# Weights per pair of quads, kept rows and rotation tables inside the MLP stage, in a two-layer model kernel

**Profiler page.** The page is one execution under the profiler, slowest core; times in us unless marked ns, Lnnn a source line. Parts: engine busy times, 40 slices in busy tenths (PEclk is TensorE's granted clock), DMA queues, the critical chain, the costliest instruction groups (busy, mean ns, idle before and its releaser), DMA issues. The chain is left out here.

```text
span 6280.2 us, 172165 instructions
## 1 busy us (share of the span) xinstructions
PE 5088.8 (81%) x62372; PEld 3018.0 (48%) x62372; DVE 4814.6 (77%) x8259; ACT 3339.4 (53%) x4888; POOL 3326.7 (53%) x3129
## 2 busy tenths in 40 slices
PE   6999999999999985886867966999967758887880
PEld 2444444444444333564655634666645546666440
DVE  5999999999999984897965355677759928888334
ACT  4666666666666653555741212444447627777440
POOL 4444454444444313665634573555547728877673
PEclk9999999999999997998979976999979959999995
DMA  1111111111111122221123641000011112222443
GB/s 47 51 45 51 48 47 47 49 44 50 47 48 48 43 58 77 54 56 35 43 69 89 141 118 44 17 17 18 14 29 38 32 52 64 62 63 56 154 141 108
DMA packets 610383, 363.38 MB, mean 58 GB/s; under 512 B 66217, under 2 KB 586732, under 8 KB 609772
## 3 DMA queue, kind: packets, MB, share of 16 engines
q1 hardware_dynamic: 588572, 328.56, 18.7%
q0 software_dynamic: 11648, 21.26, 1.8%
q10 hardware_dynamic: 9552, 5.58, 0.3%
HBM read 200.28 MB, written 66.85 MB: 43 GB/s over the span
## 5 line engine op out<-in xcount | busy, mean ns | idle before, releaser
L1409 ACT ACTIVATE mb_dA<-ps,mb_a_neg 128x1024 f32<-128x1024 f32 x1008 | 1124.1, 1115 | 788.6 <-PE ps L1167 787.8
L1845 DVE TENSOR_TENSOR mb_m<-mb_dA,ps 128x704 f32<-128x704 f32 x1008 | 892.7, 886 | 32.2
L1852 DVE TENSOR_TENSOR ps<-mb_m,ps 128x704 f32<-128x704 f32 x992 | 880.5, 888 | 0.1
L1150 PE MATMUL ps<-mb_m,mb_ident 128*32 128x320 f32 x7936 | 740.8, 445 | 7.2
L1199 PE MATMUL ps<-mb_m,mb_cz 128*32 128x256 f32 x8064 | 622.3, 380 | 31.2 <-issue 14.4
L1839 DVE TENSOR_TENSOR mb_m<-mb_dA,ps 128x320 f32<-128x320 f32 x1008 | 484.6, 481 | 84.8 <-PE ps L1150 65.9
L1182 PE MATMUL ps<-mb_ur,mb_bl 64*128 64x256 bf16 x4032 | 387.9, 271 | 49.5 <-DVE mb_m L1845 42.7
L1199 PEld LDWEIGHTS ps<-mb_m,mb_cz 128*32 128x32 f32 x8064 | 255.3, 110 | 324.0 <-issue 51.0
L1167 PE MATMUL ps<-mb_ur,mb_sel 64*128 64x256 bf16 x4032 | 396.3, 275 | 17.8 <-DMA mb_ur<-mb_pc 12.4
L1705 POOL TENSOR_TENSOR mb_ys<-mb_ys,mb_cbu 128x256 f32<-128x256 f32 x64 | 46.9, 733 | 531.5 <-ACT mb_ys L1506 530.6
L1167 PEld LDWEIGHTS ps<-mb_ur,mb_sel 64*128 64x128 bf16 x4032 | 114.9, 94 | 375.8 <-issue 251.2
(11 more groups left out here) (507 smaller groups left out, 13224.1 us busy)
## 6 DMA issues: line engine op xcount, KB each, us to landing
mb_ur<-mb_pc SPq DMA_DIRECT2D x768, 64.0 KB
mb_bl<-mb_pc SPq DMA_DIRECT2D x576, 64.0 KB
ef_w<-in_ef_w SPq DMA_DIRECT2D x35, 515.5 KB
mx_w<-in_mx_w SPq DMA_DIRECT2D x39, 384.0 KB
moe_made<-mx_y SPq DMA_DIRECT2D x39, 256.0 KB, 2.4
ea_wqk<-in_ea_wqk SPq DMA_DIRECT2D x70, 129.0 KB
ea_wvo<-in_ea_wvo SPq DMA_DIRECT2D x70, 128.5 KB, 2.2
ea_x<-hidden SPq DMA_DIRECT2D x280, 32.0 KB, 2.0
```

The source lines that it names most:

```text
L1150: mm = nc.tensor.matmul(out[c:c + 32], weights[:, c:c + 32], moving, start=start, stop=stop, skip_group_check=not grouped)
L1409: nc.scalar.activation(dA[:, t % RING].rearrange("p (g n) -> p g n", g=2), ps[:, DT:DT + 2, :], ACT.Exp, scale=a_neg[:, 0:1]).then_inc(dA_ ...
L1845: nc.vector.tensor_tensor(m[:, t % RING, DVE_PART], dA[:, t % RING, DVE_PART], state(u, t - 1, DVE_PART), ALU.mult).then_inc(md_ready.sem, 1)
L1852: nc.vector.tensor_tensor(h, m[:, t % RING, DVE_PART], h, ALU.add).then_inc(hd_ready.sem, 1)
```

**Old kernel.**

| what | value |
| --- | --- |
| time, median of 3 runs | 6274.42 us (6267.34 to 6280.37) |
| the profiled execution's own time | 6281.87 us |
| its span | 6280.2 us |
| TensorE, VectorE, ScalarE, GpSimd busy | 5088.8, 4814.6, 3339.4, 3326.7 us |
| VectorE busy between 5300 and 5400 us (routed attention) | 89.08 us |
| VectorE busy between 2350 and 2400 us (MLP) | 34.93 us |
| granted TensorE clock between 5050 and 5150 us (routing) | 0.50 of full |
| products of a 128x32 by a 128x320 tile (Mamba, line 1150) | 7936, busy 740.8 us in all |
| copy of 128x512 from PSUM on ScalarE (MLP, line 2145) | 0.67 us |
| stores of the combining stage (line 3887) | 16, issued from 6155.3 to 6274.0 us |

**Reference program.**

```python
# rotation in the first cross attention: pos is (B, S)
ang = pos.astype(jnp.float32)[:, None, :, None] * inv_freq
cos, sin = (jnp.cos(ang), jnp.sin(ang))
...
# masked cross attention of layer 1
score = score * mask
score = jnp.where(score == 0, jnp.float32(NEG_INF), score)
...
# last stage of layer 1: two of four encoder experts for each batch
gate_logits = x.mean(axis=1) @ gate_w.T + gate_b
_, top_idx = jax.lax.top_k(gate_logits, K)
gate_weights = jax.nn.softmax(gate_logits, axis=-1)
...
    o = jnp.einsum('bhqk,bhkd->bhqd', attn, v).transpose(0, 2, 1, 3).reshape(b, s, d)
    o = o @ ow.T + ob
    x = _layernorm(x + o, n1w, n1b)
    ff = jax.nn.relu(x @ l1w.T + l1b) @ l2w.T + l2b
    return _layernorm(x + ff, n2w, n2b)
...
return jnp.einsum('be,ebsd->bsd', gate_weights * mask, expert_outs)
```

**Modification.** In routed attention the expert's weights are fetched once for a pair of quads; the bias bo is a part of the same tile as wqk (the host lays it out repeated over 128 rows), and there are two buffers instead of four. Masked attention stores its rows a second time, into an SBUF tensor that stays; routing and combining read x from there. Routing sums each batch with wide products and picks the sums with narrow ones. Combining gathers four chunks deep instead of two. The rotation tables are computed in the MLP stage, loaded by three DMAs and stored by two.

```diff
+    def pair_signal(self, name, per=1):
+
+        first, second = (self.semaphore(f"{name}{u}") for u in range(2))
+        return SlotSignal([first, first, second, second], per)
...
-        WS = 4 if plan else 1
-        wqk = st.sb("wqk", [128, WS, 258])
+        WS = 2 if plan else 1
+        wqk = st.sb("wqk", [128, WS, 386 if plan else 258])
...
-            bo = st.sb("bo", [128, WS, 128])
+            bo = wqk[:, :, 258:386] if plan else st.sb("bo", [128, 1, 128])
...
-        wl_loaded = st.slot_signal("wl_loaded", 2, slots=4)
-        wt_loaded = st.slot_signal("wt_loaded", 1, slots=4)
+        wl_loaded = st.pair_signal("wl_loaded")
+        wt_loaded = st.pair_signal("wt_loaded")
...
         def slot(u):
 
-            return u if plan else 0
+            return u // 2 if plan else 0
...
                         fetch(i, u)
-
-                        sp.wait_ge(qk_taken.sem, qk_taken.at(i - 4))
-                        sp.sem_inc(passed.sem, 1)
-                        e = look_up(experts, i, 3)
-                        sp.dma_start(wqk[:, u], w["wqk"][bass.ds(e, 1)].rearrange("a p n -> p (a n)")).then_inc(
-                            wl_loaded.of(u), 16)
-                        sp.dma_start(bo[:, u], w["bo"][bass.ds(e, 1)].to_broadcast([128, 128])).then_inc(wl_loaded.of(u), 16)
...
+                def weights_in(i, u):
+
+                    sp.wait_ge(qk_taken.sem, qk_taken.at(i - 3))
+                    sp.wait_ge(biased.sem, biased.at(i - 3))
+                    sp.sem_inc(passed.sem, 1)
+                    e = look_up(experts, i, 3)
+                    sp.dma_start(wqk[:, slot(u)], w["wqk"][bass.ds(e, 1)].rearrange("a p n -> p (a n)")).then_inc(
+                        wl_loaded.of(u), 16)
+
+                def weights_out(i, u):
+
+                    sp.wait_ge(scaled.sem, scaled.at(i - 3))
+                    sp.sem_inc(passed.sem, 1)
+                    e = look_up(experts, i, 3)
+                    sp.dma_start(wvo[:, slot(u)], w["wvo"][bass.ds(e, 1)].rearrange("a p n -> p (a n)")).then_inc(
+                        wt_loaded.of(u), 16)
...
                 def late(i, u):
 
-                    if plan:
-                        sp.wait_ge(scaled.sem, scaled.at(i - 4))
-                        sp.sem_inc(passed.sem, 1)
-                        e = look_up(experts, i, 3)
-                        sp.dma_start(wvo[:, u], w["wvo"][bass.ds(e, 1)].rearrange("a p n -> p (a n)")).then_inc(
-                            wt_loaded.of(u), 16)
...
+                    if kept is not None:
+                        sp.dma_start(kept[:, bass.ds(2 * i, 2)], y[:, u]).then_inc(y_stored.of(u), 16)
...
                     store(k, u)
                     if mask is None and live(k + 4):
                         late(k + 4, u)
+                    if plan and u % 2 and live(k + 3):
+                        weights_out(k + 3, (u + 3) % 4)
                     if live(k + 8):
                         lead(k + 8, u)
+                    if plan and u % 2 and live(k + 7):
+                        weights_in(k + 7, (u + 3) % 4)
...
+                lead(1, 1)
+                sp.dma_start(freq[:], dram["rope_freq"]).then_inc(pos_loaded.sem, 16)
+                sp.dma_start(sign[:], dram["rope_sign"]).then_inc(pos_loaded.sem, 16)
+                pos = dram["pos"]
+                sp.dma_start(pos_i[:], bass.AP(pos.tensor, pos.offset, [[N, PARTS], [0, 8], [1, N]])).then_inc(
+                    pos_loaded.sem, 16)
...
+                    if k == CHUNKS - 4:
+                        sp.wait_ge(sine.sem, sine.at(0, 1))
+                        sp.wait_ge(signed.sem, signed.at(0))
+                        for z in range(2):
+                            table = bass.AP(tables[z].tensor, tables[z].offset, [[N, PARTS], [B * S, 8], [1, N]])
+                            sp.dma_start(table, turned[:, z]).then_inc(turns_stored.sem, 16)
+                sp.wait_ge(turns_stored.sem, turns_stored.at(0))
...
+                def sine_of(z):
+
+                    act.wait_ge(reduced.sem, reduced.at(0, 7 * z + 9))
+                    nc.scalar.activation(turned[:, z], turned[:, z], ACT.Sin).then_inc(sine.sem, 1)
 
                 def scale(i, u):
                     act.wait_ge(rstd_ready.sem, rstd_ready.at(i))
@@ -2170,6 +2154,8 @@
                         scale_x(j + 2, two)
                     if live(j):
                         silu(j, 1)
+                    if isinstance(j, int) and j in (1, 3):
+                        sine_of(j // 2)
...
+                def reduce_angle(first, last):
+
+                    for n in range(first, last):
+                        if n == 0:
+                            dve.wait_ge(pos_loaded.sem, pos_loaded.at(0))
+                        else:
+                            dve.wait_ge(reduced.sem, reduced.at(0, n))
+                        z, m = (n - 2) // 7, (n - 2) % 7
+                        if n == 0:
+                            ins = nc.vector.tensor_copy(angle[:], pos_i[:])
+                        elif n == 1:
+                            ins = nc.vector.tensor_scalar(angle[:], angle[:], freq[:, 0:1], None, ALU.mult)
...
+                def give_sign():
+                    dve.wait_ge(sine.sem, sine.at(0))
+                    nc.vector.tensor_scalar(turned[:, 1], turned[:, 1], sign[:, 0:1], None, ALU.mult).then_inc(signed.sem, 1)
...
+                    if isinstance(j, int) and -2 <= j < 3:
+                        reduce_angle((0, 4, 8, 11, 14, 16)[j + 2], (0, 4, 8, 11, 14, 16)[j + 3])
+                    if isinstance(j, int) and j == HI:
+                        give_sign()
...
-                n = TILES // PARTS
-                for k in range(PARTS):
-                    sp.dma_start(x[:, n * k:n * k + n], x_in[n * k:n * k + n].rearrange("t p d -> p t d")).then_inc(
-                        x_loaded[k].sem, 16)
...
-                for t in range(TILES):
-                    if t % (TILES // PARTS) == 0:
-                        k = t // (TILES // PARTS)
-                        pe.wait_ge(x_loaded[k].sem, x_loaded[k].at(0))
-                    mm = nc.tensor.matmul(ps[:, 0, 2 * t:2 * t + 2], x[:, t], average[:], start=True, stop=True)
...
+                for r in range(4):
+                    for c in range(4):
+                        mm = nc.tensor.matmul(ps[32 * c:32 * c + 32, r, :], average[:], x[:, 16 * r + c:16 * r + 16:4, :],
+                                              start=True, stop=True)
+                    mm.then_inc(sum_done.sem, 1)
+                for r in range(4):
+                    pe.wait_ge(sum_taken.sem, sum_taken.at(0, r + 1))
+                    for t in range(4):
+                        n = 8 * (4 * r + t)
+                        mm = nc.tensor.matmul(ps[:, 4, n:n + 8], sums[:, r, 128 * t:128 * t + 128], pick[:], start=True,
+                                              stop=True)
...
+                for r in range(4):
+                    act.wait_ge(sum_done.sem, sum_done.at(0, r + 1))
+                    nc.scalar.copy(sums[:, r], ps[:, r, :]).then_inc(sum_taken.sem, 1)
...
-        part = [st.sb(f"part{r}", [128, 2, 4, 128]) for r in range(2)]
+        part = [st.sb(f"part{r}", [128, DEEP, 4, 128]) for r in range(2)]
...
-            eng.wait_ge(added.sem, added.at(i - 2))
+            eng.wait_ge(added.sem, added.at(i - DEEP))
...
-                    sp.dma_start(x[:, u], tiles_of(x_in, i, 4)).then_inc(loaded[0].of(u), 16)
...
-                load(0, 0)
-                load(1, 1)
-                with looped(nc, sp, 0, CHUNKS // 2 - 1) as r:
-                    for u in range(2):
-                        load(2 * r + (u + 2), u)
-                        store(2 * r + u, u)
-                for u in range(2):
-                    store(CHUNKS - 2 + u, u)
+                for u in range(3):
+                    load(u, u)
+                with looped(nc, sp, 0, CHUNKS // DEEP - 1) as r:
+                    for u in range(DEEP):
+                        load(DEEP * r + (u + 3), (u + 3) % DEEP)
+                        store(DEEP * r + u, u)
+                load(CHUNKS - 1, 3)
+                for u in range(DEEP):
+                    store(CHUNKS - DEEP + u, u)
...
+                for u in range(DEEP):
                     gather(act, "act", u, u, 1, range(6), loaded[1].of(u))
-                with looped(nc, act, 1, CHUNKS // 2) as r:
-                    for u in range(2):
-                        gather(act, "act", 2 * r + u, u, 1, range(6), loaded[1].of(u))
+                with looped(nc, act, 1, CHUNKS // DEEP) as r:
+                    for u in range(DEEP):
+                        gather(act, "act", DEEP * r + u, u, 1, range(6), loaded[1].of(u))
...
-                for u in range(2):
+                for u in range(3):
                     fetch(u, u)
-                with looped(nc, pool, 0, CHUNKS // 2 - 1) as r:
-                    for u in range(2):
-                        scale(2 * r + u)
```

(108 more changed lines are left out.)

30 lines of the change are left out of this document (12 added, 18 removed).

**Estimate beforehand.** The prediction took each of four places to be bounded by something other than the engines' arithmetic. Tables -26, routing -20, routed attention about -33, combining -5 and masked attention 0 to 1 summed to -83: 6191 us, between 6166 and 6218.

**After the run.** The edit saved 1.1% of the run time.

The changed kernel takes 6203.39 us (median of four runs, 6200.39 to 6207.22) against 6270.88 us for the kernel before in the same session. The ratio is 0.9888 with a 95% interval of 0.9872 to 0.9904: 70 us less, between 60 and 80. The forecast was 6191, range 6166 to 6218.

What follows compares the result with a forecast made beforehand.

Steps and rivals of the forecast that it cites:

- Tables: Rotation tables: their stage's 30 us vanish, 4 us are charged for the same work in the MLP stage; net -26 us.
- Routing: Routing stage: loads of x go (-10 us); wide products, copies and narrow products take about 17 us (another -10); -20.
- Routed attention: Routed attention: queue falls from 9.29 to some 7.5 us, VectorE sets about 8.75; seventy quads win 0.45 each, about 33 us.
- Combining: Combining: the queue loses the load of x, 0.44 us and its gap, but other gathers are nearly as long; -5 us.
- The other side: Output-side weights late, 2.5 us in each of 35 pairs, MLP stalled 5 more: 92 us back, near 6283; slower 0.02.
- Masked attention: Masked attention: the copy to the kept rows adds a transfer per step, off the path; 0 to 1 us.

**Why the prediction was right, and where its terms were not.**

The forecast said 6191 us, a gain of 83; the measured time is 6203.39 us, a gain of 70 (ratio 0.9888, 0.9872 to 0.9904). **The main cause of the gain is not the weights' fetch.** It is three other places: the table stage that vanished (24 to 26 us), the routing stage with its rows already on chip and wide products (32 us), and the combining stage without its load of x (12 us). The fetch per pair, forecast as the largest term, gave 6 us in its stage, and the kernel with that part alone was not measurably faster (ratio 0.9998, 0.9989 to 1.0007).

- **Tables: forecast -26, measured -24 to -26.** The step was to take the whole stage, 30 us from its first load to that of the next stage, as a gain, and to charge 4 us for the same work inside the MLP stage. MLP and table stage together fell from 159.2 to 134.8 us in the changed kernel and to 133.1 us with this part alone, which took 6244.2 us against 6275.8 for the kernel before in that session. The charge came out at 4 to 6 us.
- **Routing: forecast -20, measured -32.5.** The direction was right, both terms were too small. The loads of x were priced at their 10.11 us of issue; with the rows on chip and the products left as they were, the stage was 14.8 us shorter. Some 3 us of the difference are the first constant, which stood behind those loads and took 3.52 us to issue before and 0.36 us after. The new products and copies were priced at 17 us; they took 9.6, from 5031.10 to 5040.66. The price came from 93 ns for each record of a product in the Mamba stage, with 320 columns at full clock, scaled to 512 columns and half the clock: 298 ns, or 9.5 us for the 32 records that the sixteen wide products leave. They took 184 ns each, 5.89 us. The clock is the smaller part of that: the 20 records that started while the granted clock was 0.50 (the level of 1.2 GHz) came in groups of four, 0.85 us from one group to the next, which is 213 ns each. So the Mamba products' pace, scaled by columns and clock, was too high a price; what sets that pace was not tried. Side by side in four groups of 32 output rows, as the new products are, the Mamba products were too, and the forecast's price had that in it. The Trainium skill's page TensorE: Matmul & The Clock Gate, section Why this matters for your kernels, states that products with few output rows run concurrently when each writes its own group of 32 partitions; the trace agrees, the four of a group start within 0.03 us of one another, though each is 1060 ns long at 0.50. The granted clock then rose from 0.50 to 1.00 (2.4 GHz) while the last 12 ran, and the 32 records of narrow products behind them took 3.74 us. Narrow products on the same rows, without the wide ones, stayed at 0.50 and took 27.47 us.
- **Routed attention: forecast -33, measured -6. This is the step that failed.** It saw rightly that the queue was saturated at about 9.3 us per quad, with waits for x behind it, and that its load would fall; the queue now rests 3 us in one quad of the two shown. It then named VectorE, busy 89 of 100 us, as the next limit and forecast 8.75 us a quad. That figure does not follow from its rows: 89% of 9.29 us is 8.3 us, and from 9.29 to 8.75 it is 0.54 us a quad, not the 0.45 that it counted. And the missing 11% were not free time that a faster queue could fill: they were a dependence. Each quad's sum waits for ScalarE's exponentials, these for the subtraction, this for the maximum, and the maximum stood behind the previous sum in VectorE's order. That loop takes 9.19 us, the same before (from one sum to the next, 5504.92 to 5514.11) and after (5440.93 to 5450.12), nearly as long as the queue's pace, so the one hid behind the other. Of the 6 us that remained, 4 lie before the first quad's residual sum and 1 in the pace of the other 69. Two runs show it together: with the maximum moved ahead of the sum, out of the loop, the kernel with the old fetch stayed at 9.22 us a quad and 6272.9 us, and the kernel with the new fetch went to 8.60 us a quad and 6166.3 us, its stage 41 us shorter than with the other order. A gain of the forecast's size was there, but it needed both limits to be lifted.
- **Combining: forecast -5, measured -12.** The forecast saw 0.44 us of issue and a gap go with the load of x, but counted 5 us for the 16 chunks, 0.3 us each, because the other two queues' gathers are nearly as long. But x stood last in SyncE's list and was the last arrival for all 16 chunks, so that its removal took 0.7 us from each: with two chunks in flight instead of four, and x on chip, the stage took 155.2 us, against 166.3 before and 154.2 with four. The depth is worth 1 us as long as there are two output buffers, for whose old stores VectorE then waits 36.3 us in all; with four output buffers, and the gates laid out as they are read, the stage took 143.4 us.
- **The other side: weights that come late.** The forecast feared that weights asked for one period ahead instead of two would hold TensorE. In the changed kernel one wait of 1.1 us, at the start of the stage, names them; with the loop taken out too, at 8.60 us a quad, one of 0.9 us.
- **Masked attention** took 0.8 us more with the second store, inside the forecast 0 to 1.

Two of the four terms came out 20 us better than forecast together and one 27 us worse. That the total came out 13 us from the forecast is luck in part: errors of 20 and 27 us cancelled. Still open: expert feed-forward, which the change doesn't touch, took 296 to 298 us in every kernel with the paired fetch and 294 in the three without. TensorE was busy 276.3 us in it after, at a granted clock of 0.96, against 274.1 us at 0.97 before, which is half of the 4 us; why the clock and the rest differ wasn't tried.

**What to carry to other kernels.**

When a saturated queue or engine is relieved, the next limit need not be the busiest engine's busy time; it can be a loop of dependences and of program order through several engines. Follow one value from a quad (four batches, one turn of the loop) to the same place in the next, across engines, and add up; if that sum is close to the present period, as 9.19 us was to 9.22 here, the relief buys next to nothing until an instruction is moved out of the loop. Two limits of equal length hide each other, and each fix tried alone measures as nearly zero; try them together before dropping either. A stage of its own for a few microseconds of arithmetic costs its loads, stores and barriers, here 25 us, and rows that a later stage needs are cheapest when they never leave the chip.

**What the runs showed of the hardware.**

- **Small vector instructions can be held by GpSimd, and the time looks like work.** A `tensor_tensor` on 128x2 numbers, both inputs in SBUF, took 161 ns where GpSimd was idle and 1.82 us under GpSimd's 1.89 us instruction, ending 15 to 20 ns behind it; the profile counts this as VectorE busy time (290.5 of 300 us, against 257.9 in the changed kernel). Taking the maximum first in the layer-0 self attention lost 38 us in that stage and its mixture in this way; with `tensor_scalar` instructions of one SBUF tensor and per-partition operands, 270 ns each, it gained 16. 55 of those 64 started under a GpSimd instruction, and none took more than 275 ns. The Trainium skill's page SBUF — State Buffer, section SBUF: two separate sides, states that VectorE and GpSimd share a pair of ports as an exclusive lock, which a VectorE instruction with two SBUF inputs needs against a GpSimd instruction that reads SBUF; the trace agrees: both VectorE instructions have two SBUF inputs, both of GpSimd's read SBUF, and each VectorE instruction ends as GpSimd's does.
- **The granted clock differed with the shape of the products.** Back-to-back products of a 128x128 tile with 2 columns stayed at 0.50 for 27 us although TensorE was busy without a gap; while products of 128x32 tiles with 512 columns, four side by side, ran from the same 0.50, it rose to 1.00. Which side of the shape counts, the columns or the tiles side by side, was not separated.
- **The queue pays for pieces.** Two loads of the gates in pieces of 8 bytes held SyncE's queue for 9.38 us; the same numbers in one contiguous row for each partition, 1.14 us.
